# Combining stage: GpSimd makes the residual sum of the tile two ahead before, not after, the finished tile's product with the weights

## The edit

In its round for tile n, GpSimd makes `h0` of tile n+2 ahead of its wait for the finished sum of tile n and ahead of `y` of tile n; before, it did so behind `y`. No instruction is added or taken away.

```diff
                 def body(n, r, quarter, s):
+                    if inside(n, 0, 2):
+                        add_residual(n + 2, (r + 2) % 4, quarter + (r + 2) // 4)
                     pool.wait_ge(s_acc, n * 4 + 20)
                     nc.gpsimd.tensor_tensor(y[:, r, :], acc[:, r, :], wf4[:, :], ALU.mult).then_inc(s_y, 1)
-                    if inside(n, 0, 2):
-                        add_residual(n + 2, (r + 2) % 4, quarter + (r + 2) // 4)
                     if inside(n, 2, 0):
                         shifted(n + -2, (r - 2) % 4)
```

## The program it belongs to

```python
def forward_scan(x, ...):
    h = x + mamba_mixer(rmsnorm(x, rms_w1), ...)
    return rmsnorm(h, rms_wf)
...
xs = jnp.stack([x, x[:, :, ::-1], x[:, ::-1], x[:, ::-1, ::-1]], axis=0)
...
out = out.reshape(4, BT, H, W, C)
o = (out[0] + out[1][:, :, ::-1] + out[2][:, ::-1] + out[3][:, ::-1, ::-1]) / 4.0
return layernorm(o, ln_w, ln_b)
```

## Baseline

| | |
|---|---|
| median of 3 runs | 9733.18 us (9725.85 to 9735.13) |
| the profiled execution: its own time, its span | 9732.94 us, 9730.9 us |
| busy share of the span: PE, DVE, ACT, POOL | 89%, 78%, 58%, 70% |
| `h0` of the combining stage, first and last start | 9276.6 and 9552.1 us |
| `y` of tile 0 and of tile 61, start | 9287.04 and 9551.29 us |

### Its profile

One profiled execution on the slowest core, in us unless ns is written; L12 is line 12 of the kernel. 1 busy time (PEld: TensorE's weight loads), 2 busy tenths in 40 slices (PEclk: granted clock), 3 DMA queues, 4 the chain that ended last, 5 costly groups with the idle time before them and its releaser, 6 DMA issues. The chain is left out here.

```text
span 9730.9 us, 147107 instructions
## 1 busy us (share of the span) xinstructions
PE 8660.8 (89%) x39146; PEld 5459.7 (56%) x39250; DVE 7602.7 (78%) x8838; ACT 5680.4 (58%) x10464; POOL 6833.2 (70%) x3380
## 2 busy tenths in 40 slices
PE   8999998978988998888898989888889889988778
PEld 2774676645555555555555555555555555555557
DVE  7005201249999999999999999999999999999955
ACT  1222122346667776667676676766667766677653
POOL 0000000139999999999999999999999999999941
PEclk9999999988899888989888898888988988898899
DMA  0000001433333333333333333333333333333342
GB/s 25 13 13 26 9 13 46 139 97 104 105 105 107 105 103 104 107 105 105 105 102 105 106 106 104 105 103 106 105 107 104 104 104 107 105 105 106 96 145 69
DMA packets 582831, 884.33 MB, mean 91 GB/s; under 512 B 57204, under 2 KB 242520, under 8 KB 580968
## 3 DMA queue, kind: packets, MB, share of 16 engines
q1 hardware_dynamic: 582039, 874.93, 29.0%
HBM read 778.24 MB, written 96.47 MB: 90 GB/s over the span
## 5 line engine op out<-in xcount | busy, mean ns | idle before, releaser
L1351 POOL TENSOR_TENSOR mm_hc<-mm_h,mm_c 128x1024 f32<-128x1024 f32 x2048 | 4808.6, 2364 | 543.1 <-DVE mm_h L1301 505.6
L1301 DVE TENSOR_TENSOR_SCAN mm_h<-mm_da,mm_carry,mm_p_x 128x512 f32<-128x512 f32 x3072 | 3755.1, 1264 | 0.0
L1052 PE MATMUL mm_p_y<-mm_ident,mm_hc 128*128 128x128 f32 x16384 | 2514.4, 304 | 120.9 <-POOL mm_hc L1351 69.2
L1052 PEld LDWEIGHTS mm_p_y<-mm_ident,mm_hc 128*128 128x128 f32 x16384 | 2064.2, 156 | 707.7 <-issue 566.0
L1283 DVE TENSOR_TENSOR mm_p_x<-mm_du,mm_p_b 128x512 f32<-128x512 f32 x3072 | 1947.2, 679 | 137.0 <-issue 69.9
L1185 ACT ACTIVATE mm_da<-mm_dt,mm_a 128x512 f32<-128x512 f32 x3072 | 2043.5, 715 | 12.6 <-POOL mm_dt L1332 2.6
L1294 DVE TENSOR_TENSOR_SCAN mm_h<-mm_p_x,mm_carry,mm_bu 128x512 f32<-128x512 f32 x1024 | 1253.0, 1265 | 261.8 <-POOL mm_bu L1342 149.7
L1342 POOL TENSOR_TENSOR mm_bu<-mm_du,mm_b 128x1024 f32<-128x1024 f32 x512 | 1210.7, 2365 | 2.1 <-DMA mm_b<-bc 1.8
L1173 ACT ACTIVATE mm_p_x<-mm_dt,mm_a 128x512 f32<-128x512 f32 x1024 | 703.3, 691 | 801.8 <-DVE mm_h L1301 801.8
L1033 PE MATMUL mm_p_b<-mm_parts,mm_pick 48*128 48x512 bf16 x1536 | 658.8, 429 | 493.4 <-DVE mm_p_x L1283 492.1
L1191 ACT ACTIVATE mm_carry<-mm_h,mm_keep_now 128x2 f32<-128x2 f32 x2047 | 590.3, 288 | 762.5 <-DVE mm_h L1301 607.6
(11 more groups left out here) (232 smaller groups left out, 9600.7 us busy)
## 6 DMA issues: line engine op xcount, KB each, us to landing
mm_c<-bc SPq DMA_DIRECT2D x2048, 256.0 KB, 3.2
mm_b<-bc SPq DMA_DIRECT2D x512, 256.0 KB, 3.5
xn<-fc_xn SPq DMA_DIRECT2D x256, 128.0 KB, 2.1
mm_xn<-xn SPq DMA_DIRECT2D x64, 512.0 KB, 4.5
mix<-mm_out SPq DMA_DIRECT2D x128, 256.0 KB, 3.4
co_xo<-mix SPq DMA_DIRECT2D x128, 256.0 KB, 2.8
at_xT<-in_xT SPq DMA_DIRECT2D x4, 2048.0 KB, 10.5
at_xnow<-in_x SPq DMA_DIRECT2D x16, 512.0 KB, 4.5
```

What stands on the lines that cost most here:

```text
L1052: mm = nc.tensor.matmul(y_block(tb, j), hc[:, k % HB, j, tb * P:(tb + 1) * P], ident_sb[:, :], is_transpose=True, start=False, stop=(k % N ...
L1301: nc.vector.tensor_tensor_scan(h[:, k % 4, j, :], da[:, k % 4, j, :], p_x[:, j, :], carry[:, p, k, j:j + 1], ALU.mult, ALU.add).then_inc(s ...
L1351: nc.gpsimd.tensor_tensor(hc[:, k % HB, :, :], h[:, k % 4, :, :], c_sb[:, k % CRING:k % CRING + 1, :].broadcast_to([P, 2, T]), ALU.mult).t ...
```

## Expected

A ring of waits set 4.36 us a combining-stage tile; afterwards three close limits, TensorE's seven matmuls highest, would leave 3.1 us. 61 x (4.33 - 3.1) = 75 us saved gave 9659 us, range 9645 to 9682 us.

## On the chip

Run time went down by 0.85%.

The changed kernel takes 9647.78 us (median of 4 runs, 9642.89 to 9649.99) where the kernel before takes 9729.51 us (4 runs, the three above and one more, 9725.75 to 9735.13). The ratio is 0.9915, with a 95% interval of 0.9898 to 0.9932: about 82 us less. The profiled execution took 9646.13 us, its span is 9644.3 us.

The account below looks back on a forecast made before the run.

Parts of the forecast that it names:

- `y` and the sum leave the ring: Combining stage: y (0.79 us) and the residual sum with hand-over (0.94 us) leave the 4.36 us turn, up to 1.73 us.
- TensorE at seven matmuls, 3.01 us: Combining stage: six gathering matmuls and one for column sums, 0.43 us apart, limit a tile to 3.01 us.
- VectorE at 2.96 us: Combining stage: VectorE's work per tile, 4.36 - 1.40 = 2.96 us, is one of three close next limits.
- a shorter ring near 2.95 us: Combining stage: VectorE's mean and variance, ScalarE's root and squares, last step of the sum; remains near 2.95 us.
- 3.1 us a tile: Combining stage: expected tile time after the change, from three close limits plus some loss where the loop turns; 75 us saved.
- the floor that the prediction named: Combining stage: tiles no faster than TensorE's seven matmuls, 3.01 us each, which puts the kernel at 9653 us.
- 3.5 us a tile: Combining stage: tile time if VectorE and GpSimd slow each other more, putting the kernel at 9682 us.
- Loads at about 215 GB/s: Combining stage: loads would rise from 153 to about 215 GB/s, a rate the start of the stage reached.
- The way to end slower: Combining stage: TensorE without pauses gets the lower clock; at half speed 6.0 us a tile, about 9835 us; slower 0.02.

## Review

### Why the prediction was right

The forecast was 9659 us, 75 us less than before; the kernel took 9647.78 us, 82 us less.

**Main cause.** In the kernel before, each tile's time was one turn of a ring: GpSimd finished `y`, then made the residual sum of the tile two ahead, ScalarE squared it, VectorE made the reciprocals and the last step of the next tile's sum, and the next `y` waited for that. The change lets the sum be made while GpSimd would otherwise idle, and a tile falls from 4.36 to 3.02 us in the steady stretch. Over tiles 0 to 61 that is 80.7 us of the 86.6 us between the profiled spans, and the timed difference is 82 us. Two runs show that it is the wait: moving the sum further behind `y`, so that it ended 0.69 us later, cost 41 us (5.04 us a tile), and leaving it where it was but making it three tiles ahead gave the whole gain (9640.97 us, 3.02 us a tile).

**`y` and the sum leave the ring, up to 1.73 us a tile.** Right. ScalarE's wait for the sum and VectorE's wait for the roots, 1.40 us each, vanished. Of the 1.73 us, 1.34 us (4.36 - 3.02) were collected before the next limit held.

**TensorE at seven matmuls, 3.01 us, is among the next limits.** Right, and it is the one. Its matmuls start 0.43 us apart without a break. In a run of the changed kernel that leaves out one matmul of each tile, the tile fell to 2.85 us. The busy share alone could not have said so: TensorE reads as busy for all of a stretch both with seven matmuls, where it is the limit, and with six, where 2.85 - 6 x 0.43 = 0.27 us of each tile go by without a new matmul. The Trainium skill, page "Perfetto Trace Analysis", section "Identifying the Most-Contended Engine", says that the matmul's busy share is not a good measure of how close TensorE is to its limit, because pipelined instructions look smaller in the trace, and sends the reader to the weight loads. Here those were busy 26.41 of 30 us (88%) with seven matmuls and 14.01 of 18 us (78%) with six, so the trace agrees that they tell more; but the matmul's share misled by reading full, not small. The start-to-start times and the run with less work decided it.

**VectorE at 2.96 us and a shorter ring near 2.95 us as close rivals.** Both were put too high, and neither was the limit. The 2.96 us were the turn less one idle gap, 4.36 - 1.40. VectorE's pace without a gap is 2.85 us, seen with one matmul fewer, where it was busy for all of a stretch of 18 us between two turns of the loop: there it starts an instruction before the one ahead of it has ended (two reciprocals of 0.15 us start 0.07 us apart), and ahead of a gap that overlap is lost. The shorter ring, from VectorE's mean and variance over ScalarE's root and squares to the last step of the sum, fits into 2.85 us as well, since one turn of it still makes one tile there.

**3.1 us a tile, for three limits this close and some loss where the loop turns.** This is the term that was mis-sized: the stage reached the floor that the prediction named, 3.01 us. The loop holds 12 tiles, so once in 12 tiles the engines branch back to its start; that is a turn of the loop. It does cost in one tile, which takes 3.46 us. But the next three tiles run at 2.84 to 2.94 us and make it good (3.46 + 2.84 + 2.85 + 2.94 = 12.09 us for four tiles, 4 x 3.02 = 12.08 us), as the starts of `y` in the changed kernel's timeline show:

```profile
9319.19 0.72 POOL L1629 TENSOR_TENSOR co_y<-co_acc,co_wf 128x256 f32<-128x256 f32 x1 [0.63 <-DVE co_acc L1515]
...
9322.65 0.84 POOL L1629 TENSOR_TENSOR co_y<-co_acc,co_wf 128x256 f32<-128x256 f32 x1 [1.13 <-DVE co_acc L1515]
...
9325.49 0.83 POOL L1629 TENSOR_TENSOR co_y<-co_acc,co_wf 128x256 f32<-128x256 f32 x1 [0.46 <-DVE co_acc L1515]
...
9328.34 0.83 POOL L1629 TENSOR_TENSOR co_y<-co_acc,co_wf 128x256 f32<-128x256 f32 x1 [0.46 <-DVE co_acc L1515]
...
9331.28 0.83 POOL L1629 TENSOR_TENSOR co_y<-co_acc,co_wf 128x256 f32<-128x256 f32 x1 [0.55 <-ACT co_xs L1585]
```

The limit, TensorE, kept its pace through that turn; its column sums on either side of it are 3.02 us apart:

```profile
9319.33 0.59 PE L1471 MATMUL cw_p_sum<-cw_x,cw_ones 128*128 x2
...
9322.35 0.59 PE L1471 MATMUL cw_p_sum<-cw_x,cw_ones 128*128 x2
```

It gathers two tiles ahead into three PSUM buffers, which would account for this; no run changed their number. VectorE, which lost time at the turn, is the faster of the two and catches up. With one matmul fewer VectorE is the limit, and the turn's 3.45 us is not made good: the next tiles are 2.85 us again. The trace of before already spoke against a loss: there the tile behind a turn was shorter, 4.12 us from the `y` at 9447.21 us to the next, against 4.36 us.

So the mean was 3.01 us and not 3.1 us, and the stage gave 80.7 us instead of 75 us. The time came out 11 us under the forecast: 5.7 us by this term, 3.7 us because a fourth run lowered the median of before from 9733.18 to 9729.51 us, 0.8 us because 9733.18 - 75 is 9658.2 us and not 9659 us, and about 1 us outside tiles 0 to 61. The prediction's own floor was 9653 us, and its range went 8 us below that without a term for it; that the time fell there was mostly the lower base, which is luck and not the mechanism.

**3.5 us a tile, if VectorE and GpSimd slow each other more.** They did not: VectorE's centring (the layer norm's subtraction of the mean, with its weights) took 0.95 us, and GpSimd's second and third instruction of a tile 0.91 and 0.72 to 0.73 us, before and after the change.

**Loads at about 215 GB/s.** Right: 218 GB/s, and no engine waited for a load in the steady stretch.

**The way to end slower: TensorE without pauses falls to the lower clock.** It did not. The granted clock reads 1.00, the level of 2.4 GHz, in the stretches from 9300 to 9450 us, though TensorE had no pause. The lower level, 0.50, came where TensorE had paused. The first stretch of before read 0.83 because it held 0.50 up to 9280 us, behind 5 us (9270 to 9275 us) in which TensorE did nothing, and about 1.00 after that; so that row was no sign of what work without pauses would bring. In the changed kernel the clock fell in the last tiles (0.67 from 9468 to 9470 us, 0.50 behind that), where TensorE had only single column sums left, with 0.9 to 2.3 us of idle time before each.

### What to carry to other kernels

Where several engines each show the same gap in every tile, look for a ring through them, and ask of each instruction in it whether it needs the turn's result or is merely queued behind an instruction that does. Moving such an instruction ahead of the wait, or making it one tile earlier, is worth its whole time in the ring, down to the slowest engine's pace. Take that pace from start-to-start times in an unbroken run, not from busy shares, and count a turn of the loop as lost time only where it holds up the engine that is the limit.

### What the runs showed of the hardware

GpSimd's additions took longer when they ran beside VectorE's centring (the layer norm's subtraction of the mean), whichever addition it was. In a steady tile the instruction in second place behind `y` took 0.91 us and the third 0.72 us, whether the second was the sum (in the kernel before, and with the sum three tiles ahead) or `x2` (in the changed kernel, and with the sum moved further back). It is the moment and not the place: where the loop turns, the centring starts 0.79 us behind `y` and not 0.16 us, and there the second took 0.77 us and the third 0.90 us:

```profile
9320.61 0.90 POOL L1614 TENSOR_TENSOR co_h<-co_xo 128x256 f32<-128x256 f32 x1
```

In the first round of the kernel before, which has no centring yet, the second took 0.72 us. VectorE's centring, whose two tensor inputs lie in SBUF, took 0.95 us in a steady tile, and 0.48 us at the end of the stage of the kernel before, when GpSimd was idle:

```profile
9559.88 0.48 DVE L1530 SCALAR_TENSOR_TENSOR co_cen<-co_y,co_mv,co_lw 128x256 f32<-128x256 f32 x1
```

The Trainium skill, page "GPSIMD Engine Reference", section "Specifications", says that GpSimd shares its SBUF interfaces with VectorE and meets contention with VectorE instructions that have two SBUF inputs; the trace agrees. The price here is 0.91 - 0.72 = 0.19 us for GpSimd's addition, 0.83 - 0.72 = 0.11 us for `y` (0.72 us where the loop turns) and 0.95 - 0.48 = 0.47 us for VectorE's centring. The change moved that price from the sum to `x2` and left its size alone, since VectorE's centring begins 0.16 us behind `y`'s start in either order.
